# Hybrid block on one core: factors stored as a 129th column, shorter links around the recurrence

## Chip, core, metric

One core of a Trainium2 chip runs the whole program. The metric is the device time of one execution in microseconds (us). Three runs of the kernel before took 1865.89, 1868.79 and 1869.9 us, median 1868.79. Engines are named as in the profile: PE is TensorE, DVE is VectorE, ACT is ScalarE, POOL is GpSimd, SP is the engine whose queue issues almost all transfers.

## What is computed

The input x has 16 images of 56 x 56 tokens with 128 channels. Layer 0 adds windowed attention (7 x 7 windows, 4 heads, shifted) to x. Layer 1 reads each image as 3136 tokens t and adds two blocks, each after a layer norm over the channels:

```python
q = elu(q) + 1; k = elu(k) + 1
num = einsum('bti,btij->btj', q, cumsum(k v, axis=1))
den = einsum('bti,bti->bt', q, cumsum(k, axis=1)) + 1e-06
t = t + num / den                                   # linear attention

Wx = layernorm(t) @ W.T
Wx = (Wx - mean) * rsqrt(var + 1e-5) * gamma + beta   # over all tokens
def step(yt, wx_t):
    yt = sigmoid(wx_t + yt @ V.T)
    return yt, yt
t = t + scan(step, 0, Wx)                           # recurrence
```

## The kernel before

The program has three stages in one block, each engine with its own list of instructions in the order in which the code issues them; semaphores are the only order between engines. The first 780 us or so are windowed attention (`window_attention`), which the change does not touch.

**Linear attention** (`linear_attention`, line 618) goes through 196 units of 256 tokens (two chunks of 128). One Python loop over steps n gives each engine its part, each for another unit: at step n, PE makes queries and keys of unit n (line 781), turns tokens of n + 1 (767), adds up the key-value state of n - 2 (`outer`, 832), makes the numerators of n - 3 (846, 850) and the second moments of n - 8 (`moments`, 861). DVE divides and adds the residual (`attend`, 1083) into tn, the tokens t after the block, which waits for the numerators in the PSUM bank b_num. `numerators` waits on `attended`, since all units share that bank. At a later step DVE takes statistics of tn (`measure`, 1057, `aggregate`, 1069), and POOL turns the variance into the layer norm's factor with a power (`statistics`, 965 and 971). Each POOL row holds four values: two of a unit that enters and two of the unit that left seven units before. ACT scales tn by the factor (`scale_tokens`, 938), and the products of the scaled tokens are summed over all units in b_gram.

SP stores each unit's tn to the DRAM tensor t2 as soon as it is attended (`store`, 717 to 723). The factors are kept apart: POOL copies two columns per unit into the table ln2_rstd (`remember`, 976). A quarter of the table at a time (98 columns) is turned by PE (771, for the last quarter 1173), copied by ACT (1157), stored to the flat DRAM tensor (`store_table`, 1164) and read back with one row per segment (`load_table`, 1169). Three quarters go during the stage, at units 57, 106 and 155; the last one after the last unit.

**The recurrence** (`scan`, line 1319) cuts each image into 16 segments of 196 steps and runs all 256 segments side by side. Twelve warm-up steps (WARM) on the last tokens of each segment give a starting state for the segment behind it; then 196 kept steps. Tokens come in tiles tb of 2, 4, 6, 4, 10, 14, ... steps. The warm-up tiles of the first three quarters of the tokens are loaded early; the rest (`load_late`) after the last unit is stored. POOL multiplies a tile by its factors (`scale_tile`, 1189), PE turns it (1383), DVE copies it out (1426), and PE sums the input's product (1393) and the state's (1402), which ACT closes with a sigmoid (1461). From the first kept step on PE also turns the states back (1410) and DVE adds the residual (1445). Between step 11 and 12 DVE copies the end states one segment on (`hand`, 1436).

Between the two stages `normalise_weights` (1214) folds the normalisation over all tokens into the weights: DVE copies b_gram (1102), PE multiplies (1249), a chain of small DVE instructions with one power on POOL (1243) gives the scaled weights, which PE turns (1251) and DVE copies to fT (1238).

At the end `compare` (1253) checks that the handed-over states and the final ones agree to 5e-7, through a chain of single DVE instructions and one turn on PE, and writes a flag; if it were set, the kept steps would run again.

## Time and profile before

| what | value |
|---|---|
| median of three runs | 1868.79 us (1865.89 to 1869.9) |
| the profiled execution | 1865.68 us |
| its span, first to last instruction | 1863.6 us |
| granted TensorE clock, mean | 0.996 |
| PE busy | 1819.5 us, 98% of the span |
| DVE busy | 1524.8 us, 82% |
| ACT busy | 1216.4 us, 65% |
| POOL busy | 1014.2 us, 54% |
| DMA | 186.99 MB, 100 GB/s over the span |

The span stands inside the execution's own time; 2.1 us lie around it. Busy shares are averages over three stages. A wait is worth something only in a stretch where PE is not full, so the stretches and the timeline of the seams say more than the table.

### The profile page before, as it was taken

The page shows a single profiled execution, that of the slowest core. Times are in us where ns is not written, and L with a number is a line of the kernel's source. Part 1 is how long each engine was busy: PE and PEld are TensorE (multiplying, and loading weights), DVE is VectorE, ACT ScalarE, POOL GpSimd, SP SyncE. Part 2 cuts the span into 40 slices and gives each one's busy share as a digit, 9 for nine tenths or more (in the row PEclk, how much of TensorE's full clock was granted, in tenths as well). Part 3 has the DMA queues.
Part 4 walks back from the last instruction along what each step waited for, and adds up shares of the span by engine and source line. Part 5 has one row for each costly group of instructions (what it writes and reads, how often), then busy time and mean ns, then how long its engine had stood idle before and what let it go on. Part 6 is the DMA issues. An engine that isn't in the chain of part 4 may idle for free.

```text
span 1863.6 us, 57678 instructions
## 1 busy us (share of the span) xinstructions
PE 1819.5 (98%) x19572; PEld 1611.6 (86%) x19572; DVE 1524.8 (82%) x4707; ACT 1216.4 (65%) x3183; POOL 1014.2 (54%) x1177
## 2 busy tenths in 40 slices
PE   5999999999999999899999999999999998999998
PEld 4888888888888888799999999999999997788886
DVE  6888888888888888688888888888888886566665
ACT  4888888888888888566666666666666665333333
POOL 5888888888888888533333333333333434432331
PEclk9999999999999999999999999999999999999999
DMA  4333333333333332122222222222223222556543
GB/s 147 106 106 106 106 106 106 106 106 106 106 106 106 106 85 80 47 72 68 69 69 66 70 69 64 69 69 67 69 69 92 69 64 83 205 175 221 186 165 126
DMA packets 207875, 186.99 MB, mean 100 GB/s; under 512 B 14696, under 2 KB 191712, under 8 KB 207584
## 3 DMA queue, kind: packets, MB, share of 16 engines
q1 hardware_dynamic: 207008, 182.93, 32.7%
q8 instruction: 164, 2.69, 0.6%
q14 instruction: 127, 1.04, 0.2%
q10 hardware_dynamic: 576, 0.33, 0.1%
HBM read 105.93 MB, written 77.27 MB: 98 GB/s over the span
## 4 chain that ended last, share of the span: by engine, by line
PE 96%; DVE 1%; DMA 1%; ACT 0%; issue 0%; POOL 0%; SPq 0%; DVEq 0%; POOLq 0%; ACTq 0%
PE k_psum L781 9%; PE k_psum L336 7%; PE k_psum L286 6%; PE k_psum L279 6%; PE k_psum L304 6%; PE k_psum L351 5%; PE k_psum L320 5%; PE k_psum L1402 5%; PE k_psum L1393 5%; PE k_psum L832 5%; PE k_psum L846 5%; PE k_psum L793 5%; PE k_psum L850 5%; PE k_psum L816 5%; PE k_psum L861 5%; PE k_psum L270 4%
## 5 line engine op out<-in xcount | busy, mean ns | idle before, releaser
L965 POOL TENSOR_SCALAR la_spread<-la_mv 128x4 f32<-128x4 f32 x203 | 46.2, 228 | 481.6 <-DVE la_mv L1069 481.6
L587 POOL TENSOR_TENSOR wa_prob<-wa_prob,wa_peak 128x784 f32<-128x784 f32 x128 | 195.0, 1523 | 119.4 <-DVE wa_peak L469 119.4
L911 ACT ACTIVATE la_ve<-k_psum 128x256 f32<-128x256 f32 x196 | 75.6, 386 | 231.8 <-PE k_psum L793 231.8
L971 POOL TENSOR_TENSOR la_rstd<-la_spread,k_exponent 128x4 f32<-128x4 f32 x203 | 209.9, 1034 | 17.3 <-POOL la_spread L965 0.7
L1461 ACT ACTIVATE sc_y<-k_psum,sc_cols 128x256 f32<-128x256 f32 x208 | 98.6, 474 | 180.8 <-PE k_psum L1402 180.8
L781 PE MATMUL k_psum<-la_uT,la_wt 128*128 128x256 f32 x784 | 201.9, 380 | 0.0
L594 POOL TENSOR_TENSOR wa_prob<-wa_prob,wa_inv 128x784 f32<-128x784 f32 x128 | 195.1, 1525 | 11.3 <-DVE wa_inv L430 11.3
L1025 DVE SCALAR_TENSOR_TENSOR la_fqk<-k_psum,la_raised 128x512 f32<-128x512 f32 x196 | 135.6, 692 | 77.3 <-ACT la_raised L903 77.2
L1189 POOL TENSOR_TENSOR sc_ub<-sc_tb,sc_scan_rstd 128x3584 f32<-128x3584 f32 (+6 forms) x22 | 93.2, 4239 | 175.7 <-PE k_psum L1383 174.0
L461 DVE TENSOR_TENSOR wa_prob<-k_psum,wa_bias 128x784 f32<-128x784 f32 x128 | 124.9, 976 | 74.7 <-PE k_psum L304 74.7
L903 ACT ACTIVATE la_raised<-k_psum,la_minus_one 128x512 f32<-128x512 f32 x196 | 134.8, 688 | 42.9 <-PE k_psum L781 42.7
L517 ACT ACTIVATE wa_vb<-k_psum 49x256 f32<-49x256 f32 x256 | 97.0, 379 | 92.5 <-PE k_psum L286 90.9
L320 PEld LDWEIGHTS k_psum<-k_ident,wa_prob 113*128 113x128 f32 x1024 | 118.5, 142 | 43.5 <-issue 24.6
L498 ACT ACTIVATE wa_kb<-k_psum,wa_own 128x392 f32<-128x392 f32 x256 | 136.5, 584 | 27.7 <-PE k_psum L279 27.7
L846 PE MATMUL k_psum<-la_ve,la_aT 128*128 128x129 f32 x784 | 151.8, 276 | 0.9 <-DVE la_tn L1083 0.9
L832 PE MATMUL k_psum<-la_ve,la_kt 128*128 128x129 f32 (+1 forms) x768 | 150.7, 278 | 1.8 <-ACT la_state L927 1.6
L850 PE MATMUL k_psum<-la_state,la_fqk 128*128 128x129 f32 (+1 forms) x768 | 148.9, 275 | 0.0
L606 POOL TENSOR_TENSOR wa_xb<-wa_xw,wa_bout 112x384 f32<-112x384 f32 (+1 forms) x128 | 146.7, 1146 | 0.0
L336 PE MATMUL k_psum<-wa_pT,wa_vb 128*64 128x49 f32 x4096 | 146.5, 224 | 0.1
L529 ACT ACTIVATE wa_pT<-k_psum 128x452 f32<-128x452 f32 x256 | 140.2, 548 | 8.1 <-PE k_psum L320 5.0
L336 PEld LDWEIGHTS k_psum<-wa_pT,wa_vb 128*64 128x64 f32 x4096 | 130.0, 138 | 17.7 <-ACT wa_pT L529 0.5
L320 PE MATMUL k_psum<-k_ident,wa_prob 113*128 113x113 f32 x1024 | 142.3, 261 | 1.4 <-POOL wa_prob L594 1.4
(137 smaller groups left out, 5294.5 us busy)
## 6 DMA issues: line engine op xcount, KB each, us to landing
wa_xT<-in_x_cm SPq DMA_DIRECT2D x128, 196.0 KB, 3.3
la_xc<-x SPq DMA_DIRECT2D x196, 128.0 KB, 2.1
t<-la_tn SPq DMA_DIRECT2D x196, 128.0 KB, 2.1
sc_tb<-t SPq DMA_DIRECT2D x12, 1792.0 KB, 8.2
out<-sc_ob SPq DMA_DIRECT2D x12, 1792.0 KB, 13.1
wa_xw<-in_x_tok SPq DMA_DIRECT2D x64, 224.0 KB, 2.7
wa_xw<-in_x_tok SPq DMA_DIRECT2D x64, 168.0 KB, 2.3
x<-wa_y SPq DMA_DIRECT2D x64, 168.0 KB, 2.8
```

Of the source, the lines that this page charges most:

```text
L320: mm = nc.tensor.transpose(b_pt[:, q * LANES:(q + 1) * LANES], prob[0:LANES, k % S, hp, 2 * h + p].rearrange("p j c -> p (j c)"), ident[0: ...
L336: mm = nc.tensor.matmul(b_ot[64 * hp:64 * hp + 64, c:c + WIN], vb[:, k % S, h * 2 + w // 2, w % 2, hp].rearrange("p a b -> p (a b)"), pT[: ...
L498: last = nc.scalar.activation(kb[:, k % S, slot, :], b_k[:, 0:ROWTOK], ACT.Identity, scale=own[:, slot:slot + 1])
L529: nc.scalar.activation(pT[:, k % S, h].rearrange("p a b c -> p (a b c)"), b_pt[:, 0:4 * LANES], ACT.Copy).then_inc(p_out, 1)
L587: nc.gpsimd.tensor_tensor(s, s, peak[:, k % S, :].unsqueeze(2).broadcast_to([128, PAIRS * HEADS, WIN]), ALU.subtract).then_inc(lowered, 1)
L594: nc.gpsimd.tensor_tensor(s, s, inv[:, k % S, :].unsqueeze(2).broadcast_to([128, PAIRS * HEADS, WIN]), ALU.mult).then_inc(weighted, 1)
L606: nc.gpsimd.tensor_tensor(xb[:, k, 0:count], xw[:, k, 0:count], bout[:, :].unsqueeze(1).broadcast_to([CH, count, C]), ALU.add).then_inc(x_ ...
L781: mm = nc.tensor.matmul(b_qk[:, j * 2 * P:(j + 1) * 2 * P], wt[:, j * C:(j + 1) * C], uT[:, n % S, :], start=True, stop=True)
L832: nc.tensor.matmul(b_kv[:, 0:E], kt[part, n % S, a, :], ve[part, n % S, a, :], start=fresh, stop=True, skip_group_check=True).then_inc(kv_ ...
L846: mm = nc.tensor.matmul(b_num[:, a * E:(a + 1) * E], aT[:, n % S, a, :], ve[:, n % S, a, :], start=True, stop=begins(c), skip_group_check= ...
L850: mm = nc.tensor.matmul(b_num[0:p, a * E:(a + 1) * E], fqk[:, n % S, 0, a * P:a * P + p], state[:, c % S, :], start=False, stop=True, skip ...
L971: nc.gpsimd.tensor_tensor(rstd[:, n % S, :], spread[:, :], exponent[:, 0:4], ALU.pow).then_inc(rooted, 1)
```

## The change

- t2 gets 129 columns. POOL's `remember` writes the factor into the 129th column of tn instead of a table, and the store waits for that copy (`tabled`) in place of `attended`, one step later in SP's list. The tiles tb carry the column, and `scale_tile` multiplies by it. The table, its turns, copies, transfers and their waits are gone.
- The numerators of the last but one unit go to the bank b_v (`quotient_bank`), so those of the last unit wait for an attend one unit earlier.
- In the last seven rows, where no unit enters any more, POOL takes two columns instead of four.
- The moments are divided by their count when they are copied, so the chain of the weights loses two small links.
- The sigmoid of the last warm-up step writes straight into the shifted starting states; DVE's copy is gone and only its memset stays.
- The first subtraction of the comparison moves ahead of the last residual sum, reading y; the copy to final moves behind the flag.

```diff
-    t2 = nc.dram_tensor("t2", (B, T, C), F32, kind="Internal").ap()
+    t2 = nc.dram_tensor("t2", (B, T, C + 1), F32, kind="Internal").ap()
...
-        tn = sb("tn", [P, XS, 2, C])
+        tn = sb("tn", [P, XS, 2, E])
...
+        def quotient_bank(n):
+
+            return b_v if n == UNITS - 2 else b_num
...
                 def store(n):
                     if not inside(n, UNITS):
                         return
-                    sp.wait_ge(attended, n + 1)
+                    sp.wait_ge(tabled, n + 1)
                     sp.dma_start(rows(t2, n), tn[:, n % XS]).then_inc(stored[n % XS], 16)
...
                     load(n + 4)
-                    store(n - 4)
+                    store(n - 5)
...
-                ffn.store_table(sp, PARTS - 1)
-                ffn.load_table(sp, PARTS - 1)
...
-                    if n in TURN_AT:
-                        g = TURN_AT.index(n)
-                        pe.wait_ge(tabled, TURN_UNITS * (g + 1))
-                        mm = nc.tensor.transpose(b_u[0:TURN, 2 * P:3 * P], ln2_rstd[:, g * TURN:(g + 1) * TURN], ident[:, :])
...
-                    at_least(pe, attended, n)
+                    if n == UNITS - 2:
+                        pe.wait_ge(v_out, UNITS)
+                    else:
+                        at_least(pe, attended, n if n < UNITS - 1 else n - 1)
+                    held = quotient_bank(n)
...
-                    nc.gpsimd.tensor_scalar(spread[:, :], mv[:, n % S].rearrange("p l a m -> p (l a) m")[:, :, 1], LN_EPS, None,
+                    used = slice(0 if n < UNITS else 2, 4)
+                    nc.gpsimd.tensor_scalar(spread[:, used], mv[:, n % S].rearrange("p l a m -> p (l a) m")[:, used, 1], LN_EPS, None,
...
-                    nc.gpsimd.tensor_tensor(rstd[:, n % S, :], spread[:, :], exponent[:, 0:4], ALU.pow).then_inc(rooted, 1)
+                    nc.gpsimd.tensor_tensor(rstd[:, n % S, used], spread[:, used], exponent[:, used], ALU.pow).then_inc(rooted, 1)
...
-                        nc.gpsimd.tensor_copy(ln2_rstd[:, 2 * n:2 * n + 2], rstd[:, (n + AHEAD) % S, 2:4]).then_inc(tabled, 1)
+                        nc.gpsimd.tensor_copy(tn[:, n % XS, :, C:E], rstd[:, (n + AHEAD) % S, 2:4].unsqueeze(2)).then_inc(tabled, 1)
...
-                nc.vector.tensor_copy(gram[:, :], b_gram[:, 0:E]).then_inc(gram_done, 1)
+                nc.vector.tensor_scalar(gram[:, :], b_gram[:, 0:E], 1.0 / (B * T), None, ALU.mult).then_inc(gram_done, 1)
...
-        return self.nc.gpsimd.tensor_tensor(tiles["ub"][:, slot, groups, 0:size, :], tiles["tb"][:, j % 4, groups, 0:size, :],
-                                            self.rstd[:, groups, s:s + size].unsqueeze(3).broadcast_to([SEGP, count, size, C]), ALU.mult)
+        return self.nc.gpsimd.tensor_tensor(tiles["ub"][:, slot, groups, 0:size, :], tiles["tb"][:, j % 4, groups, 0:size, 0:C],
+                                            tiles["tb"][:, j % 4, groups, 0:size, C:C + 1].broadcast_to([SEGP, count, size, C]), ALU.mult)
...
-            nc.vector.memset(begins[:, :, 0:1], 0.0)
-            dve.wait_ge(y_made, t)
-            nc.vector.tensor_copy(begins[:, :, 1:SEGS], ends[:, :, 0:SEGS - 1]).then_inc(handed, 1)
+            nc.vector.memset(begins[:, :, 0:1], 0.0).then_inc(handed, 1)
...
+            if t == NT:
+                dve.wait_ge(y_made, NT)
+                if FIRST:
+                    ffn.measure_gap(y[:, (NT - 1) % 2, :]).then_inc(final_out, 1)
...
             residual(t - 1)
...
-            nc.scalar.activation(y[:, t % 2, :], b_state[t % 2][:, 0:COLS], ACT.Sigmoid, bias=ffn.shift_bn).then_inc(y_made, 1)
+            if t + 1 == WARMED:
+                begins = start[:, :].rearrange("p (b c) -> p b c", b=B)
+                ends = b_state[t % 2][:, 0:COLS].rearrange("p (b c) -> p b c", b=B)
+                nc.scalar.activation(begins[:, :, 1:SEGS], ends[:, :, 0:SEGS - 1], ACT.Sigmoid, bias=ffn.shift_bn).then_inc(y_made, 1)
```

How it moves instructions, at the two places where most of it lies. First SP's queue at the end of linear attention: the loads of x1 (la_xc), the stores of the last units (t<-la_tn), the late loads of the warm-up tiles and the first load of the scan (L1351, in the changed kernel L1316). Before:

```order
L717 DMA la_xc<-x 128x2x128 [waits la_attended]
L723 DMA t<-la_tn 128x2x128 [waits la_attended] x9
L1177 DMA sc_tb<-t 64x256 [waits la_stored4,la_stored5,la_stored3,la_stored6,la_stored2,la_stored7,la_stored1,la_stored0]
L1177 DMA sc_tb<-t 64x512
L1177 DMA sc_tb<-t 64x768
L1164 DMA rstd_flat<-sc_turned 98x128 [waits sc_table_out]
L1169 DMA sc_scan_rstd<-rstd_flat 64x196 [waits sc_flat_out]
L1343 UNCONDITIONAL_BRANCH
L1351 DMA sc_tb<-t 128x2x512
```

and in the changed kernel:

```order
L716 DMA la_xc<-x 128x2x128 [waits la_attended]
L722 DMA t<-la_tn 128x2x129 [waits la_tabled] x10
L1144 DMA sc_tb<-t 64x258 [waits la_stored4,la_stored5,la_stored3,la_stored6,la_stored2,la_stored7,la_stored1,la_stored0]
L1144 DMA sc_tb<-t 64x516
L1144 DMA sc_tb<-t 64x774
L1308 UNCONDITIONAL_BRANCH
L1316 DMA sc_tb<-t 128x2x516
```

The table's way out and back is gone between the late loads and the scan's first load, and one more store stands behind the last load of x1. Second PE at the same place, the numerators of the last two units (two pairs of products each) between the last sum of the state and the moments. Before:

```order
L832 MATMUL k_psum<-la_ve,la_kt 128x129 [waits la_kept,la_v_out,la_k_out]
L846 MATMUL k_psum<-la_ve,la_aT 128x129 [waits la_attended,la_kept,la_v_out,la_a_out]
L850 MATMUL k_psum<-la_state,la_fqk 128x129
L846 MATMUL k_psum<-la_ve,la_aT 128x129 [waits la_kept]
L850 MATMUL k_psum<-la_state,la_fqk 128x129
L861 MATMUL k_psum<-la_u2 128x129 [waits la_scaled]
L861 MATMUL k_psum<-la_u2 128x129
L846 MATMUL k_psum<-la_ve,la_aT 128x129 [waits la_attended,la_kept,la_v_out,la_a_out]
```

and in the changed kernel:

```order
L820 MATMUL k_psum<-la_ve,la_kt 128x129 [waits la_kept,la_v_out,la_k_out]
L838 MATMUL k_psum<-la_ve,la_aT 128x129 [waits la_v_out,la_kept,la_a_out]
L842 MATMUL k_psum<-la_state,la_fqk 128x129
L838 MATMUL k_psum<-la_ve,la_aT 128x129 [waits la_kept]
L842 MATMUL k_psum<-la_state,la_fqk 128x129
L853 MATMUL k_psum<-la_u2 128x129 [waits la_scaled]
L853 MATMUL k_psum<-la_u2 128x129
L838 MATMUL k_psum<-la_ve,la_aT 128x129 [waits la_attended,la_kept,la_v_out,la_a_out]
```

The order of the products is the same; the first numerators no longer wait for `attended`, and the wait of the second asks for one unit less.

## Rows read from the trace of the kernel before

**Rows 1.** The page, part 4: the chain that ended last, by engine.
```profile
PE 96%; DVE 1%; DMA 1%; ACT 0%; issue 0%; POOL 0%; SPq 0%; DVEq 0%; POOLq 0%; ACTq 0%
```
**Rows 2.** Stretches: length, busy PE, PEld, DVE, ACT, POOL, granted clock, DMA share, GB/s.
```profile
1000.00:1050.00 50.00, 50.00 (x397) 47.49 (x396) 42.29 (x199) 32.90 (x101) 18.35 (x38) 1.00 0.24 69
1575.80:1580.00 4.20, 0.47 (x1) 0.18 (x1) 2.27 (x11) 0.00 (x0) 1.17 (x3) 0.69 0.41 112
1580.00:1584.20 4.20, 3.97 (x12) 3.04 (x13) 1.27 (x3) 0.28 (x1) 3.75 (x2) 0.50 0.90 313
```
**Rows 3.** Timeline: start, us, engine, line, idle before; PE around the first table transpose.
```profile
1003.52 1.03 PE L781 MATMUL k_psum<-la_uT,la_wt 128*128 128x256 f32 x4
...
1007.62 1.03 PE L781 MATMUL k_psum<-la_uT,la_wt 128*128 128x256 f32 x4
...
1011.60 0.60 PE L781 MATMUL k_psum<-la_uT,la_wt 128*128 128x256 f32 x2
```
**Rows 4.** Timeline at the drain of linear attention: PE, DVE and POOL.
```profile
1568.39 0.49 DVE L1057 BATCH_NORM_STATS2 la_stats<-la_tn 128x6 f32<-128x128 f32 x2
...
1568.61 0.46 PE L846 MATMUL k_psum<-la_ve,la_aT 128*128 128x129 f32 x2 [0.88 <-DVE la_tn L1083]
...
1570.22 0.60 DVE L1083 SCALAR_TENSOR_TENSOR la_tn<-k_psum,la_rden,la_xc 128x128 f32<-128x128 f32 x2
...
1571.95 0.23 POOL L965 TENSOR_SCALAR la_spread<-la_mv 128x4 f32<-128x4 f32 x1
...
1573.35 0.19 POOL L976 COPY k_ln_rstd<-la_rstd 128x2 f32<-128x2 f32 x1
```
**Rows 5.** Chain of waits at the seam, 1570 to 1580: start, us, what.
```profile
1570.85 1.79 DMA t<-la_tn
...
1572.83 0.45 SPq L1177
...
1577.20 2.05 DMA sc_scan_rstd<-rstd_flat
...
1579.38 0.62 POOL sc_ub L1189
```
**Rows 6.** Timeline at the seam: the chain of the weights, and the first input product.
```profile
1574.89 0.29 DVE L1102 COPY k_gram<-k_psum 128x129 f32<-128x129 f32 x1 [1.87 <-PE k_psum L861]
...
1578.79 0.29 DVE L1238 COPY sc_fT<-k_psum 128x128 f32<-128x128 f32 x1
...
1581.35 1.19 PE L1393 MATMUL k_psum<-sc_uT,sc_fT 128*128 128x256 f32 x2 [0.18 <-DVE sc_uT L1426]
```
**Rows 7.** Timeline at the hand-over between warm-up and kept steps.
```profile
1597.85 0.48 ACT L1461 ACTIVATE sc_y<-k_psum,sc_cols 128x256 f32<-128x256 f32 x1 [0.79 <-PE k_psum L1402]
...
1598.35 1.07 DVE L1436 COPY sc_start<-sc_y 128x240 f32<-128x240 f32 x1 [0.66 <-ACT sc_y L1461]
...
1599.57 0.67 PE L1402 MATMUL k_psum<-sc_start,sc_vT 128*128 128x256 f32 x2 [1.11 <-DVE sc_start L1436]
...
1600.28 0.47 ACT L1461 ACTIVATE sc_y<-k_psum,sc_cols 128x256 f32<-128x256 f32 x1 [1.96 <-PE k_psum L1402]
...
1600.81 0.70 PE L1402 MATMUL k_psum<-sc_y,sc_vT 128*128 128x256 f32 x2
```
**Rows 8.** Timeline of DVE at the end.
```profile
1855.97 0.28 DVE L1453 COPY sc_final<-sc_y 128x256 f32<-128x256 f32 x1
...
1856.73 0.41 DVE L1272 TENSOR_TENSOR sc_gap<-sc_gap 128x240 f32<-128x240 f32 x1
```
**Rows 9.** Groups by line and shape: count, busy us, mean ns, idle before and its releaser.
```profile
L971 POOL TENSOR_TENSOR la_rstd<-la_spread,k_exponent 128x4 f32<-128x4 f32 x203 | 209.9, 1034 | 17.3 <-POOL la_spread L965 0.7
...
L911 ACT ACTIVATE la_ve<-k_psum 128x256 f32<-128x256 f32 x196 | 75.6, 386 | 231.8 <-PE k_psum L793 231.8
...
L918 ACT ACTIVATE la_kt<-k_psum 128x256 f32<-128x256 f32 x196 | 73.8, 377 | 0.0
...
L567 POOL TENSOR_TENSOR wa_rstd<-wa_variance,k_exponent 128x1 f32<-128x1 f32 x16 | 8.9, 556 | 7.4 <-DVE wa_variance L419 7.4
```

More of the change, by code:

```diff
@@ L615, in _, with linear_attention @@
                 pipeline(step, **run, following=linear["gpsimd"](pool), join=JOIN)
-def linear_attention(nc, ctx, x1, t2, attn_wt, attn_b, masks_d, ident, ones, exponent, ln2_rstd, gram, bank,
+def linear_attention(nc, ctx, x1, t2, attn_wt, attn_b, masks_d, ident, ones, exponent, gram, bank,
                      ffn, signals, ffn_data):
@@ L698, in linear_attention @@
         steps = range(-4, UNITS + 9)
-        TURN_AT = [TURN_UNITS * (g + 1) + 8 for g in range(PARTS - 1)]
-        EARLY_AT = TURN_AT[-1] + 6
+        EARLY = 3 * UNITS // 4
+        EARLY_AT = EARLY + 14
         if True:
@@ L937, in scale_tokens @@
                     for a in range(2):
-                        last = nc.scalar.activation(u2[:, n % S, a, 0:C], tn[:, n % XS, a, :], ACT.Copy, scale=rstd[:, row, 2 + a:3 + a])
+                        last = nc.scalar.activation(u2[:, n % S, a, 0:C], tn[:, n % XS, a, 0:C], ACT.Copy, scale=rstd[:, row, 2 + a:3 + a])
                     last.then_inc(scaled, 1)
@@ L1056, in measure @@
                             for a in range(2):
-                                last = nc.vector.bn_stats(stats[:, n % S, which, a, :], tile[:, m % XS, a, :])
+                                last = nc.vector.bn_stats(stats[:, n % S, which, a, :], tile[:, m % XS, a, 0:C])
                     last.then_inc(measured, 1)
@@ L1217, in normalise_weights @@
         E = C + 1
-        mean, spread, square_mean, var, root, scale = (cols[:, i:i + 1] for i in range(6))
+        lowered, spread, var, root, scale = (cols[:, i:i + 1] for i in range(5))
         counts = {}
@@ L1234, in _ @@
             self.link(dve, nc.vector.tensor_tensor(scale, self.bn_rstd[:, :], self.gb[:, 0:1], ALU.mult))
-            self.link(dve, nc.vector.tensor_tensor(cols[:, 7:8], mean, scale, ALU.mult))
-            nc.vector.tensor_tensor(self.shift_bn, self.gb[:, 1:2], cols[:, 7:8], ALU.subtract).then_inc(self.ready, 1)
+            nc.vector.scalar_tensor_tensor(self.shift_bn, scale, lowered, self.gb[:, 1:2], ALU.mult, ALU.add).then_inc(self.ready, 1)
             dve.wait_ge(self.pchain, 3)
@@ L1251, in _, with measure_gap @@
             nc.tensor.transpose(bank[1][:, 0:C], self.scaled[:, :], self.ident[:, :]).then_inc(self.pchain, 1)
+    def measure_gap(self, states):
+        ends = states.rearrange("p (b c) -> p b c", b=B)[:, :, 0:SEGS - 1]
+        begins = self.start[:, :].rearrange("p (b c) -> p b c", b=B)[:, :, 1:SEGS]
+        return self.nc.vector.tensor_tensor(self.gap[:, :, :], ends, begins, ALU.subtract)
     def compare(self, block, bank, final_out, flag, agree):
         nc = self.nc
-        start, final = self.start, self.final
         gap, worst, worst_row, flag_f = self.gap, self.worst, self.worst_row, self.flag_f
@@ L1268, in _ @@
             dve.wait_ge(final_out, 1)
-            ends = final[:, :].rearrange("p (b c) -> p b c", b=B)[:, :, 0:SEGS - 1]
-            begins = start[:, :].rearrange("p (b c) -> p b c", b=B)[:, :, 1:SEGS]
-            link(nc.vector.tensor_tensor(gap[:, :, :], ends, begins, ALU.subtract))
             link(nc.vector.tensor_tensor(gap[:, :, :], gap[:, :, :], gap[:, :, :], ALU.mult))
```

78 lines of the change are left out of this document (21 added, 57 removed).

## The prediction

> **What bounds the kernel now.** I read the time in stretches first, then the timeline where TensorE is not full, then the chain of waits there. The chain that ended last is 96% TensorE [rows 1], and in the linear-attention stage TensorE is busy 50.00 of 50 us [rows 2]. So an edit beside TensorE's stream is worth nothing there, and an edit that takes instructions out of it is worth their issue time. What is left to win lies at the seams. From about 1572 to 1584 us TensorE mostly waits: its row from 1575.8 to 1580.0 is busy 0.47 of 4.2 us, and from 1580.0 to 1584.2 it runs at a granted clock of 0.50, the 1.2 GHz level [rows 2]. There the last unit of attention drains, its table of factors goes to memory and back, and the recurrence starts. Two smaller seams follow: the hand-over between the warm-up steps and the kept steps, and the comparison at the end. The sum below is made against the profiled execution, 1865.68 us. It is the lowest of the four that are shown, 3.1 us under the median of 1868.79; I subtract the same microseconds from that median, because nothing in the change acts on what differs between runs. About 0.2%, 3.7 us, is what a measurement of this kernel can tell from no change.
>
> **The linear stage.** Three transposes of the table, one each at three units, leave TensorE. Around one of them queries-and-keys starts at 1003.52, 1007.62 and 1011.60, so that unit took 4.10 us where its neighbour took 3.98 [rows 3]: 0.12 us each, three times, **0.35 us**. The store of a unit now waits for POOL's copy and stands one unit later in SP's queue. Nothing queued behind it suffers: the next load on SP waits for an attend that ends after that copy, and the tn slot is needed eight units on. The two table transfers per part that left SP were never waited for here. I cost all that at nothing; the cover is TensorE's full stream.
>
> **The drain.** The last unit's numerators started at 1568.61 after TensorE had waited 0.88 us for the attend of the unit before, and the last attend followed 1.61 us behind, at 1570.22 [rows 4]. With unit 194's numerators in another bank that wait is gone, and they can start at 1567.73. DVE measures unit 194 until 1568.88 [rows 4] before it turns to them, which is about when they end; so I let the last attend begin 0.85 us earlier, at 1569.37. Bounds: nothing, if another wait holds the numerators, and 0.88.
> POOL's power for the last rows takes two columns instead of four. The rows give 1034 ns for four and 556 for one [rows 9], so two are 715 by the line between them, 0.32 less. POOL's step for the last row started with no idle before it, right behind the row before [rows 4], so both shortened powers count, but the second one only until DVE's numbers arrive; I take 0.57 for the pair, between 0 (a fixed cost) and 0.64. POOL's copy, which ended at 1573.54 [rows 4], should end at 1573.54 - 0.85 - 0.57 = 1572.12.
>
> **The seam.** Before, the store of the last unit left at 1570.85 and landed 1.79 us later, the late loads began at 1572.83, 0.19 after that, the table went out and came back until 1579.25, and POOL's first late scaling began at 1579.38 [rows 5]. Now the store waits for the copy: it leaves at 1572.15, that is 1.30 later. Landing 1.79, then 0.19, then one late load. I price that load at the 2.05 us that the table's load of similar size took [rows 5], and 0.13 to POOL: 1576.31. The way out and back of the table is gone. **The gain is 1579.38 - 1576.31 = 3.07 us.** The late store alone, without the shorter drain and powers, would leave 1.65.
> The transfers now have 129 columns, and no row shows such a row length. Below, they cost nothing more (0.8% more bytes); above, I let both double, 1.79 + 2.05 = 3.84 us. I take nothing, as the bytes are nearest to the old ones.
> The Trainium skill, DMA: Bandwidth & Descriptors, "How a descriptor splits into AXI transactions", says that a piece of memory which does not start on a 256-byte boundary is fetched from the boundary below, so a 512-byte row that was two transactions becomes three. With the engines' share of 0.24 over 3.98 us for two such transfers, as the first of rows 2 has it, an estimate by this page is 0.24 us more for the store and less for the load, and the sum would be about 4.6 rather than 4.9.
> What is late next? The weights, fT. From the copy of the moments at 1574.89 to the end of fT's copy at 1579.08 it is 4.19 us [rows 6]. The last power, the last scaling and so the copy of the moments come 0.85 + 0.57 = 1.42 earlier, so fT is ready by 1577.66 even if the link that this chain loses saves nothing. It is wanted by the first input product, which started at 1581.35 [rows 6], 3.07 earlier then: 1578.28. So the tokens stay last by 0.6 us, and the shortened chain of the weights is worth nothing beyond that.
>
> **The hand-over.** The sigmoid ends at 1598.33, DVE then copies for 1.07 us, and TensorE starts at 1599.57 [rows 7]. Now ScalarE writes the shifted states itself. In an ordinary step TensorE starts 0.06 us after the sigmoid (1600.28 + 0.47 to 1600.81), so it would start at 1598.39: **1.18 us**. The strided write of 240 elements is not in the trace. Nearest are ScalarE's writes of 256 elements, 377 ns packed and 386 into a pitch of 129 [rows 9], and at the other end DVE's 1.07 for the same pattern, which would leave 0.6.
>
> **The end.** The copy of final at 1855.97 and the subtraction leave the chain: 0.76 us to the squaring at 1856.73 [rows 8]. The subtraction now stands between the last two residual sums, which delays the last by about 0.1 (it fits the gap otherwise), and the copy comes back behind the flag with some 0.4, its 0.28 and two waits. **0.26 us**; bounds 0, if the last store of out ends the block, and 0.66.
>
> Sum: 0.35 + 3.07 + 1.18 + 0.26 = **4.9 us**. From the profiled 1865.7 that is 1860.8, from the median 1863.9. The forecast is 1863.9.
>
> **Rivals.**
> *The clock.* TensorE's first work after the gap ran at 1.2 GHz from 1580.0 to 1584.2, busy 3.97 us; before that it was busy 0.47 us since 1575.8 [rows 2]. Its first transposes come 3.07 earlier and the last moments 1.42, so the gap shrinks by some 1.6 us, and the clock may not fall, or may come back sooner. At full clock the 3.97 us would be about 2.0, and the first step waits for DVE in part; I take 1.7 us more gain: 1862.2. Against it: what TensorE does inside the gap stays as scattered as it is. The Trainium skill, TensorE: Matmul & The Clock Gate, Part 1, holds the low clock to be the default, which activity lifts; the low rows behind the gap here, at 0.50, agree.
> *The wide rows cost.* Store and late loads stand in series with nothing beside them. If 129 columns lengthen them by 2.0 us together, the gain is 2.9 and the time 1865.9. At 1.2 us the gain falls under what can be told from no change. For it: each row now begins off the old grid. Against it: 0.8% more bytes.
> *The drain does not shorten,* since the state's chain holds the last numerators, or the power has a fixed cost: less 1.42, gain 3.5, 1865.3.
> *Slower: DVE becomes the bound of the linear stage.* Its writes and statistics of tn get a pitch of 129. DVE is busy 42.29 of 50 us [rows 2], so 0.6 us a unit is free. If the four instructions on tn grow by more than that, every 0.1 us beyond costs 196 units x 0.1 = 19.6 us: at 0.73 us, 25 us, or 1889. Against it: ScalarE's 386 against 377 for that very pitch [rows 9].
>
> **How the numbers follow.** The forecast 0.50, the clock 0.17, the wide rows 0.21, the drain 0.08, DVE 0.04. Faster takes the first two and the mild part (0.03) of the wide rows, 0.70; same the rest of those and the drain, 0.26; slower 0.04. The range goes from the clock's 1862.2, less the 2 us by which single runs scatter, to 1867.5, about where both transfers double (a gain of 1.0, 1867.8): 1860.0 to 1867.5.
>
> **What would show it.** Right: no table transfer; the last attend near 1569.4 and POOL's first late scaling near 1576.3, counted from the same drain, 3.1 earlier; TensorE 0.06 after the shifted sigmoid; two-column powers near 0.7 us. Wrong: a store or late load landing over 1.2 us later than before, fT after the first token copy, a unit of the linear stage above 3.98 us, or a last numerator that still waits for attended.

## The result and the profile after

| | before | changed |
|---|---|---|
| median of 13 runs each, us | 1866.34 (1865.41 to 1869.9) | 1861.40 (1859.99 to 1864.57) |
| ratio, 95% interval | | 0.9971 [0.9964, 0.9978] |
| span of the profiled execution, us | 1863.6 | 1859.8 |
| first queries and keys of the linear stage to the flag, us | 1082.24 | 1076.79 |

The changed kernel is faster by 0.29%: 1866.34 times 0.0029 is 5.4 us, the interval 4.1 to 6.7, and the medians differ by 4.94. The spans differ by 3.8 only, for two reasons that the change does not touch: the linear stage began 0.44 us later in the second profile (776.91 and 777.35), and from the flag to the end of the span it took 4.45 us in the one and 5.66 in the other. That tail is 5.26 and 5.45 us in two experiments that end as the kernel before does, and 4.64 to 5.82 in those that end as the changed one, so a difference there says nothing. From the first queries and keys to the flag the traces differ by 5.45 us, and that is the distance that I split below.

Absolute times of two traces are not compared at the seam, since each has its own start. I count from the start of the last unit's queries and keys, a row that both kernels have, and call it the mark. The two rows stand here in the timelines of TensorE, before and changed.

```profile
1559.93 1.03 PE L781 MATMUL k_psum<-la_uT,la_wt 128*128 128x256 f32 x4
```
```profile
1559.98 1.03 PE L769 MATMUL k_psum<-la_uT,la_wt 128*128 128x256 f32 x4
```

The drain and the seam of the changed kernel, from its timeline:

```profile
1567.62 0.39 PE L838 MATMUL k_psum<-la_ve,la_aT 128*128 128x129 f32 x2
...
1569.27 0.60 DVE L1070 SCALAR_TENSOR_TENSOR la_tn<-k_psum,la_rden,la_xc 128x128 f32<-128x128 f32 x2
...
1571.08 0.72 POOL L957 TENSOR_TENSOR la_rstd<-la_spread,k_exponent 128x2 f32<-128x2 f32 x1
...
1571.86 0.19 POOL L962 COPY la_tn<-la_rstd 128x2 f32<-128x2 f32 x1
...
1576.63 0.55 DVE L1198 TENSOR_TENSOR sc_cols<-sc_bn_rstd,sc_gb 128x1 f32<-128x1 f32 x1
...
1577.36 0.28 DVE L1201 COPY sc_fT<-k_psum 128x128 f32<-128x128 f32 x1
...
1577.95 0.85 DVE L1389 COPY sc_uT<-k_psum 128x256 f32<-128x256 f32 x2 [0.31 <-PE k_psum L1346]
...
1578.52 1.19 PE L1356 MATMUL k_psum<-sc_uT,sc_fT 128*128 128x256 f32 x2 [0.18 <-DVE sc_uT L1389]
...
1581.09 0.47 ACT L1430 ACTIVATE sc_y<-k_psum,sc_cols 128x256 f32<-128x256 f32 x1 [7.06 <-PE k_psum L1365]
```

and its chain of waits there (start, us, what):

```profile
1572.07 2.12 DMA t<-la_tn
...
1574.38 2.11 DMA sc_tb<-t
...
1576.56 0.62 POOL sc_ub L1156
```

The last attend is 9.29 us behind the mark, where it was 10.29 [rows 4]; POOL's last copy ends at 12.07, before at 13.61. The way of the table out and back [rows 5] is gone, and the first late scaling comes at 16.58 instead of 19.45. The store lands 2.12 us after it leaves; the 512-byte rows took 1.79. fT is ready at 1577.64, ahead of the first token copy at 1577.95: the tokens are still last.

The page's part 4 now leads with another engine:

```profile
PE 55%; issue 27%; POOL 16%; DVE 1%; DMA 1%; POOLq 0%; ACT 0%; SPq 0%; DVEq 0%; ACTq 0%
```

This is not a new bound. The chain is followed back from the last factor, whose last link is now POOL's copy, and from there to the instruction before it on POOL, through the whole linear stage; POOL was idle for 482.6 us in all ahead of the 203 instructions of one line of it (L951), and a unit of TensorE still takes 3.98 us.

The hand-over, from the timeline:

```profile
1594.98 0.46 ACT L1428 ACTIVATE sc_start<-k_psum,sc_cols 128x240 f32<-128x240 f32 x1 [0.79 <-PE k_psum L1365]
...
1595.50 0.70 PE L1365 MATMUL k_psum<-sc_start,sc_vT 128*128 128x256 f32 x2
```

TensorE starts 0.52 us after the start of that sigmoid, 0.06 after its end, where it was 1.72 [rows 7]. The end:

```profile
1851.58 0.42 DVE L1405 TENSOR_TENSOR sc_ob<-k_psum,sc_tb 128x256 f32<-128x256 f32 x1
1851.92 0.40 DVE L1236 TENSOR_TENSOR sc_gap<-sc_gap 128x240 f32<-128x240 f32 x1
...
1854.00 0.14 DVE L1242 CAST k_flag<-sc_flag_f 1x1 int32<-1x1 f32 x1
1854.18 0.30 DVE L1243 COPY sc_final<-sc_y 128x256 f32<-128x256 f32 x1
```

The flag is written 2.14 us behind the end of the last residual sum, where it was 3.10:

```profile
1855.63 0.42 DVE L1445 TENSOR_TENSOR sc_ob<-k_psum,sc_tb 128x256 f32<-128x256 f32 x1 [0.36 <-PE k_psum L1410]
...
1859.01 0.14 DVE L1278 CAST k_flag<-sc_flag_f 1x1 int32<-1x1 f32 x1
```

The stretches around the seam (columns as in rows 2) show the clock:

```profile
1572.00:1574.00 2.00, 0.97 (x6) 0.78 (x6) 0.37 (x2) 1.97 (x4) 0.04 (x1) 1.00 0.28 82
1574.00:1576.00 2.00, 0.23 (x2) 0.04 (x1) 1.11 (x5) 0.03 (x1) 0.40 (x1) 0.59 0.13 31
1577.20:1581.20 4.00, 3.79 (x11) 2.89 (x12) 1.69 (x5) 0.11 (x1) 3.29 (x2) 0.50 0.97 324
1581.20:1585.00 3.80, 3.80 (x20) 2.98 (x19) 1.27 (x3) 1.43 (x4) 1.11 (x2) 1.00 1.00 378
```

The granted clock falls in the gap, in which TensorE is busy 0.23 of 2 us, stays at 0.50, the 1.2 GHz level, while the first steps run from 1577.2 to 1581.2, and is at 1.00 behind that. Before it was the same some 3 us later [rows 2].

### The profile page after: what moved, and what is told of

It is laid out like the page before. It is cut to its first block, busy times and chain, and to the rows that moved or that the text cites. A ratio compares the mean times of both kernels' runs of the same rounds, so it can differ in the third digit from the quotient of the medians.

```text
span 1859.8 us, 57651 instructions
## 1 busy us (share of the span) xinstructions
PE 1818.6 (98%) x19568; PEld 1611.0 (87%) x19568; DVE 1523.4 (82%) x4704; ACT 1214.2 (65%) x3179; POOL 1010.3 (54%) x1177
## 3 DMA queue, kind: packets, MB, share of 16 engines
q8 instruction: 164, 2.69, 0.6%
q14 instruction: 128, 1.05, 0.2%
## 4 chain that ended last, share of the span: by engine, by line
PE 55%; issue 27%; POOL 16%; DVE 1%; DMA 1%; POOLq 0%; ACT 0%; SPq 0%; DVEq 0%; ACTq 0%
POOL la_rstd L957 11%; PE k_psum L331 7%; PE k_psum L281 6%; PE k_psum L274 6%; PE k_psum L299 6%; PE k_psum L315 5%; PE k_psum L346 5%; PE k_psum L1365 5%; PE k_psum L1356 5%; PE k_psum L265 4%; POOL la_spread L951 3%; PE k_psum L1346 2%; PE k_psum L1373 2%; POOL la_tn L962 2%; POOLq L40 0%
## 5 line engine op out<-in xcount | busy, mean ns | idle before, releaser
L951 POOL TENSOR_SCALAR la_spread<-la_mv 128x4 f32<-128x4 f32 (+1 forms) x203 | 45.8, 226 | 482.6 <-DVE la_mv L1055 482.5
L957 POOL TENSOR_TENSOR la_rstd<-la_spread,k_exponent 128x4 f32<-128x4 f32 (+1 forms) x203 | 207.5, 1022 | 17.2 <-POOL la_spread L951 0.4
L1156 POOL TENSOR_TENSOR sc_ub<-sc_tb 128x3584 f32<-128x3584 f32 (+6 forms) x22 | 92.8, 4222 | 173.6 <-PE k_psum L1346 172.4
```

Of the source, the lines that this page charges most:

```text
L957: nc.gpsimd.tensor_tensor(rstd[:, n % S, used], spread[:, used], exponent[:, used], ALU.pow).then_inc(rooted, 1)
```

## The experiments

u_ takes something out of the changed kernel, b_ puts one thing into the kernel before, x_ goes beyond the change. u_bank, u_bank_pow, b_wide and u_turn_chain ran once each (1863.20, 1864.65, 1867.40 and 1862.55 us), so of these only the distances in the trace are read. One table holds what the traces gave, in us from the mark; the load is the first late load of tokens.

| | last copy ends | store lands after | load lands after | first late scaling | fT ready | first sigmoid |
|---|---|---|---|---|---|---|
| before | 13.61 | 1.79 | | 19.45 | 19.15 | 23.99 |
| b_hand | 13.62 | 1.80 | | 19.78 | 19.17 | 24.32 |
| b_wide | 13.60 | 2.04 | | 19.97 | 19.15 | 24.50 |
| changed | 12.07 | 2.12 | 2.11 | 16.58 | 17.66 | 21.11 |
| u_hand | 12.07 | 2.18 | 2.19 | 16.72 | 17.55 | 21.25 |
| u_bank | 13.07 | 2.10 | 2.16 | 17.60 | 18.68 | 22.13 |
| u_bank_pow | 13.70 | 2.29 | 2.26 | 18.54 | 19.62 | 23.08 |
| u_turn_chain | 12.07 | 2.21 | 2.17 | 16.73 | 17.95 | 21.27 |
| x_end | 12.07 | 2.27 | 2.25 | 16.87 | 17.70 | 21.40 |
| x_clock | 12.07 | 2.11 | 2.67 | 17.14 | 17.34 | 20.61 |
| x_warm | 12.08 | 2.12 | 2.78 | 17.16 | 17.34 | 20.29 |
| x_short | 12.08 | 2.14 | 2.34 | 16.73 | 17.56 | 21.10 |

**u_hand: the hand-over alone undone.**

```diff
-            nc.vector.memset(begins[:, :, 0:1], 0.0).then_inc(handed, 1)
+            nc.vector.memset(begins[:, :, 0:1], 0.0)
+            dve.wait_ge(y_made, t)
+            nc.vector.tensor_copy(begins[:, :, 1:SEGS], ends[:, :, 0:SEGS - 1]).then_inc(handed, 1)
...
-            if t + 1 == WARMED:
+            if False:
```

> The changed kernel with the hand-over put back to VectorE: ScalarE writes the last warm-up states as in every step, and VectorE copies them, shifted, into start. My theory (the hand-over is a link of its own on the path, worth 1.2 us): from the start of the last warm-up sigmoid to TensorE's product with start 1.7 us again instead of 0.52, everything behind it 1.2 us later, so about 1862.6 us against the changed kernel's 1861.4, and all distances ahead of it as in the changed kernel. Rival (the recurrence has slack there, as the steps behind it wait for something else): the distance grows by 1.2 us but the first kept steps catch up, and the last residual sum is less than 0.5 us later.

Measured 1862.75 us, ratio 0.9975 [0.9965, 0.9984], which can't be told from the changed kernel's 0.9971 [0.9964, 0.9978]; the trace can. Sigmoid to product is 1.71 us, and the last residual sum stands 272.09 us behind the first sigmoid, where the changed kernel has 270.91: 1.18 us later, all of it kept to the end. The recurrence has no slack that takes it up. From u_hand's timeline:

```profile
1594.39 0.47 ACT L1433 ACTIVATE sc_y<-k_psum,sc_cols 128x256 f32<-128x256 f32 x1 [0.79 <-PE k_psum L1365]
1594.90 1.06 DVE L1399 COPY sc_start<-sc_y 128x240 f32<-128x240 f32 x1 [0.66 <-ACT sc_y L1433]
...
1596.10 0.67 PE L1365 MATMUL k_psum<-sc_start,sc_vT 128*128 128x256 f32 x2 [1.10 <-DVE sc_start L1399]
```

**b_hand: the hand-over alone done**, the reverse of that edit in the kernel before.

> The kernel before with one edit alone: ScalarE writes the last warm-up states, shifted, into start, and VectorE only clears the first columns. My theory: TensorE's product with start begins 0.52 us after that sigmoid instead of 1.72, and all behind it is 1.2 us earlier; about 1.2 us less than the kernel before, at the edge of what the comparison can tell. Its last store of 512-byte rows is a second look at that landing: 1.8 us again, if the 2.04 to 2.29 us of the six kernels with 516-byte rows come from the row length, and over 2.0 if 1.79 was chance. Its end is that of the kernel before: the flag 3.1 us behind the last residual sum.

Sigmoid to product 0.51 us, and 1.23 us gained from the first sigmoid to that product. The time, 1865.60 against 1867.12 us, ratio 0.9996 [0.9987, 1.0005], can't tell it from no change: this step is shown by the trace alone. The store of 512-byte rows landed after 1.80 us. The flag came 2.91 us behind the last residual sum, not the 3.1 that I expected.

**u_bank: the second bank undone.**

```diff
-            return b_v if n == UNITS - 2 else b_num
+            return b_num
...
-                    if n == UNITS - 2:
-                        pe.wait_ge(v_out, UNITS)
-                    else:
-                        at_least(pe, attended, n if n < UNITS - 1 else n - 1)
+                    at_least(pe, attended, n)
```

> The changed kernel with unit 194's numerators in the old bank, so that the last unit's numerators wait for the attend of unit 194 again. Distances are counted from the start of the last unit's queries and keys. My theory (the bank is worth 0.85 us, all of it on the path of the last factor): the last attend starts at 10.2 to 10.3 us as in the kernel before, not at 9.3; the store of the last unit leaves 0.85 to 1.0 later (about 13.0 instead of 12.1) and so does the first late scaling (about 17.5 instead of 16.6). Rival (POOL's powers for the rows before are the path, and the attend has slack under them): the store leaves less than 0.4 later.

The last attend is back at 10.29 us, the copy's end and the late scaling are 1.00 and 1.02 later: all of the bank's gain reaches the first late scaling. Behind the first sigmoid u_bank loses another 0.82 us: the last residual sum stands 271.73 us behind it, as in u_bank_pow, where the changed kernel has 270.91. In u_bank, whose first sigmoid starts at 1581.88, the granted clock is still at 0.50 behind it, and TensorE, full in both, gets through fewer products than in the changed kernel, whose first sigmoid starts at 1581.09 (u_bank, changed):

```profile
1582.00:1584.00 2.00, 2.00 (x7) 1.62 (x6) 0.42 (x1) 0.40 (x2) 0.32 (x1) 0.50 1.04 419
```
```profile
1582.00:1584.00 2.00, 2.00 (x12) 1.57 (x10) 0.70 (x2) 0.85 (x2) 0.00 (x0) 1.00 0.98 371
```

So by these rows it counts how far the low clock reaches into the first steps, and the time of this single run doesn't price the bank. No run takes this part alone.

**u_bank_pow: bank and two-column powers undone**, with `used = slice(0, 4)` beside the edit above.

> The changed kernel with the old bank and with all four columns in the last powers: what is left of the seam's change is the table's round trip gone and the store that waits for the last factor. My prediction's working put this version's gain at the first late scaling at 1.65 us against the kernel before (0.35 less if the wider rows keep the landing of 2.1 us): the first late scaling at 17.8 to 18.2 us from the start of the last unit's queries and keys, where the kernel before has 19.4 and the changed one 16.6. Rival (the powers are not on the path, the bank is everything): about 17.5, as with the bank alone put back.

The first late scaling came at 18.54 us, outside what I expected: the powers cost 0.63 us more than with the bank alone, as my theory had it, but of the 1.65 us that I had left for the store and the table only 0.91 remain. From this kernel's chain:

```profile
1574.13 2.29 DMA t<-la_tn
...
1576.61 2.26 DMA sc_tb<-t
```

That is 0.50 on the store's 1.79 and 0.21 on the load's 2.05. The 2.05 belongs to the table's load, however. The first late load of tokens lands after 2.1 us with 512-byte rows (the kernel before, b_hand) and with 516-byte rows (b_wide, the changed kernel), so a price of the longer row is shown for the store only.

**b_wide: rows of 129 columns alone**, in the kernel before.

```diff
-    t2 = nc.dram_tensor("t2", (B, T, C), F32, kind="Internal").ap()
+    t2 = nc.dram_tensor("t2", (B, T, C + 1), F32, kind="Internal").ap()
...
-        tn = sb("tn", [P, XS, 2, C])
+        tn = sb("tn", [P, XS, 2, E])
```

> The kernel before, with its table, but with rows of 129 columns in tn, t2 and tb; the 129th column holds ones and is not used. It does the wide rows alone. My theory (516-byte rows cost a few tenths of a us per small transfer and nothing in the stage): the last unit's store lands 2.0 to 2.2 us after it leaves, against 1.79 in the kernel before; the late loads end before the table's as they did, so that the first late scaling comes at most 0.4 us later than the 19.4 us from the start of the last unit's queries and keys, and a unit of the linear stage stays at 3.98 us. Rival (the wide rows cost nothing, and the 2.12 us of the changed kernel come from what else is under way when its store leaves): 1.8 us. Rival (wide rows are dear): store and late load over 1 us longer together.

From its chain, with the table still on its way out and back:

```profile
1571.09 2.04 DMA t<-la_tn
...
1575.10 2.81 DMA rstd_flat<-sc_turned
1577.92 2.08 DMA sc_scan_rstd<-rstd_flat
```

The store leaves from the same place as before and lands 0.25 us later. The late scaling is 0.52 later, more than the 0.4 that I allowed: the table's store took 2.81 us, where it took 2.58 before. Its rows are the same in both kernels, and b_hand's took 2.92, so that part is scatter. A unit of the linear stage takes 3.98 to 3.99 us. Ten stores of 516-byte rows landed after 2.04 to 2.29 us, two of 512-byte rows after 1.79 and 1.80. The 196 stores of the stage say the same, by the pages of the kernel before, b_wide and the changed kernel (last column: median us to landing):

```profile
t<-la_tn SPq DMA_DIRECT2D x196, 128.0 KB, 2.1
```
```profile
t<-la_tn SPq DMA_DIRECT2D x196, 129.0 KB, 2.5
```
```profile
t<-la_tn SPq DMA_DIRECT2D x196, 129.0 KB, 2.2
```

In the same place of the queue the longer row costs 0.4 us there. The changed kernel's stores stand elsewhere in the queue and cost only 0.1 more than the old ones, so the place counts beside the row. The Trainium skill, DMA: Bandwidth & Descriptors, "How a descriptor splits into AXI transactions", has a piece that does not start on a 256-byte boundary fetched from the boundary below. The prediction's estimate by that page was 0.24 us more for the store, and the last store of b_wide, with 0.25, agrees. Whether the grid or the four bytes more do it wasn't tried apart.

**u_turn_chain: the three transposes and the old chain of the weights put back**, two places far apart. The spare transposes turn another tile, and nothing copies or moves what they leave.

```diff
+                    if n in (57, 106, 155):
+                        mm = nc.tensor.transpose(b_u[0:98, 2 * P:3 * P], wt[:, 0:98], ident[:, :])
...
-            self.link(dve, nc.vector.scalar_tensor_tensor(var, bank[0][:, C:E], lowered, spread, ALU.mult, ALU.add))
+            self.link(dve, nc.vector.tensor_tensor(square_mean, mean, mean, ALU.mult))
+            self.link(dve, nc.vector.scalar_tensor_tensor(var, spread, 1.0 / (B * T), square_mean, ALU.mult, ALU.subtract))
```

> The changed kernel with two parts put back that lie far apart: one spare transpose of 98 columns in units 57, 106 and 155 of the linear stage, where the table's transposes stood, and the old chain of the weights (the scale in later links, a link more for the square of the mean and one for the shift). My theory: such a unit takes 4.10 us where its neighbours take 3.98, so the stage from its first to its last queries and keys is 0.3 to 0.4 us longer; fT ends 0.3 to 0.7 us later, still before the copy of the first tokens, and the first late scaling, the first sigmoid and all behind them stand where they were, but for the 0.3 us by which the store and the late load scatter. Rival (the shorter chain is worth what it saves): the first sigmoid later by as much as fT.

Such a unit took 4.10 us:

```profile
1000.69 1.03 PE L771 MATMUL k_psum<-la_uT,la_wt 128*128 128x256 f32 x4
...
1004.67 1.03 PE L771 MATMUL k_psum<-la_uT,la_wt 128*128 128x256 f32 x4
...
1008.77 1.03 PE L771 MATMUL k_psum<-la_uT,la_wt 128*128 128x256 f32 x4
```

The stage took 783.58 us against 782.63, more than the 0.36 of three units; 0.56 of it sits in a single unit at 1433.28, which took 4.54 us where units around it take 3.98, in a place that the edit does not touch. fT was ready 0.29 us later, and the first sigmoid came 0.16 later, just as much as the late scaling (0.15). The shorter chain of the weights is worth nothing while the tokens are last.

**x_end: the copy behind the flag left out.**

```diff
-            nc.vector.tensor_copy(self.final[:, :], self.tiles["y"][:, (WARM + STEPS - 1) % 2, :])
```

> The changed kernel without the copy of the last states behind the flag (it leaves out what only a repeated pass would read). My theory (VectorE's copy is the last to end, 0.34 us behind the flag): the span ends 0.3 us earlier, counted from the last residual sum. Rival (the last store of the output, which leaves at about the last residual sum and lands some 2.2 us later, ends the block anyway): no difference over 0.1 us.

1862.04 us, ratio 0.9973 [0.9964, 0.9982]. From the flag to the end of the span it took 5.64 us with the copy gone and 5.66 with it. As that tail scatters by a us from run to run, SyncE's own waits at the end of the block are the better witness. Of the changed kernel:

```profile
SPq L1322 <- DMA out<-sc_ob: 1.8, 1, 1.8
SPq L84 <- PEq L84: 0.2, 1, 0.2
```

and of the kernel before:

```profile
SPq L1357 <- DMA out<-sc_ob: 1.7, 1, 1.7
SPq L89 <- PEq L89: 1.1, 1, 1.1
```

SyncE, once the last store has landed, waited 1.1 us for the others before and now waits 0.2, with the copy as in x_end without it: the copy costs nothing, and my theory of it fell. The shorter comparison counts almost in full, and the store is next in line, 0.2 us away. The rival's result held, though the store doesn't quite end the block.

**x_clock: spare products in TensorE's gaps.** Sixteen in all, on a bank that nothing reads.

```diff
+                    if n >= UNITS - 2:
+                        nc.tensor.matmul(b_at[:, 0:C], ident[:, :], wt[:, 0:C], start=True, stop=True)
+                        nc.tensor.matmul(b_at[:, 0:C], ident[:, :], wt[:, 0:C], start=True, stop=True)
...
+            for _ in range(10):
+                nc.tensor.matmul(bank[3][:, 0:C], self.ident[:, :], self.ident[:, :], start=True, stop=True)
             pe.wait_ge(self.chain, counts["scaled"])
```

> The changed kernel with 16 spare 128-column products on TensorE (identity times identity or weights, into a bank that nothing reads) in the gaps of the seam: two ahead of each of the last two moments, two ahead of the product of the weights, ten behind it. Rival of the prediction (the low clock is a price of the gap, worth 1.7 us): the granted clock stays at 1.00 from 1570 to 1585, the stretch from the first token transpose to the first sigmoid shrinks from 3.9 us to about 2.2, and the time falls by about 1.7 us. My theory (the clock falls with TensorE's idleness, but what starts behind the gap also waits for POOL's second scaling and VectorE's copies): the clock stays up, and the stretch shrinks by 0.7 to 1.5 us. It fails if the spare products are run at half speed and hold up the transpose of the weights.

1860.76 us, ratio 0.9970 [0.9958, 0.9982]. The granted clock stayed at 1.00, and first token transpose to first sigmoid took 2.81 us instead of 3.86:

```profile
1574.00:1579.40 5.40, 4.25 (x32) 3.64 (x32) 2.39 (x10) 1.63 (x3) 1.16 (x2) 1.00 0.23 62
1579.40:1582.20 2.80, 2.29 (x12) 1.61 (x13) 1.18 (x3) 0.00 (x0) 1.50 (x2) 1.00 0.99 297
```

Only half of that arrives: the first sigmoid is 0.50 earlier than in the changed kernel. Both late tiles come later here. The first load took 2.67 us and its scaling starts 0.56 later; the second took 3.6 instead of 2.9 and its scaling starts 0.69 later, at 18.54 us from the mark. It is the second that TensorE waits for. My theory's size held, the prediction's 1.7 did not. The Trainium skill, TensorE: Matmul & The Clock Gate, Part 1, takes the low clock for the default, which activity lifts; this run agrees.

**x_warm: the same, and the second late load on ScalarE's queue.** SyncE's wait for the last unit's store also goes behind its seven others.

```diff
-                for j in range(len(WARM_PLAN)):
+                for j in (0, 2):
                     ffn.load_late(sp, ffn.tiles, signals, j)
...
+                ffn.load_late(act, ffn.tiles, signals, 1)
```

> The changed kernel with the spare products that held the clock up, and with two shorter steps ahead of the tokens: the wait for the store of the last unit stands last of the eight waits for stores (three waits of 0.06 us each stood behind it), and ScalarE's queue issues the second late load beside SP's first. My theory (with the clock up, the second late tile is what the first sigmoid waits for): POOL scales the second late tile right behind the first, without the 0.8 us of idling, and the first sigmoid comes 1.0 to 1.8 us earlier than in the changed kernel; about 1860 us, 1.4 us under the changed kernel. Rival (the loads share what moves them, and two at a time land later): no earlier than with the clock alone, 0.5 us under the changed kernel.

1861.32 us, ratio 0.9968 [0.9956, 0.9980]. POOL scales the second tile without idling behind the first, transpose to sigmoid takes 2.46 us, and the first sigmoid is 0.82 earlier than in the changed kernel, less than the 1.0 that I had as the least. The stretches show the clock:

```profile
1574.00:1577.50 3.50, 2.51 (x21) 2.12 (x19) 2.08 (x9) 0.00 (x0) 1.21 (x3) 1.00 0.47 114
1577.50:1580.00 2.50, 2.10 (x12) 1.72 (x13) 1.18 (x3) 0.03 (x1) 2.29 (x2) 1.00 0.93 301
```

**x_short: x_warm with three spare products behind the product of the weights instead of ten.**

> The last of these kernels with three spare products behind the product of the weights instead of ten, so that TensorE is idle for some 1.8 us while the late loads are under way. In both kernels with ten the first late load took 2.67 and 2.78 us, in the others 2.11 to 2.26. If TensorE's spare work is what holds that load up, it lands in 2.1 to 2.3 us again and the first late scaling comes at 16.6 us from the start of the last unit's queries and keys, not 17.16; if the clock then stays up as well, the first sigmoid comes at about 19.8 us, where the changed kernel has 21.1. If chance or the second queue's load holds it up, it stays at 2.6 to 2.8. If the clock falls, the stretch from the first token transpose to the first sigmoid is some 3.3 us or more again instead of 2.5, and the ten products were needed.

1861.90 us, ratio 0.9974 [0.9964, 0.9985]. The load took 2.34 us, between the two, so what lengthens it is not settled. The clock fell, TensorE being idle for 1.75 us ahead of the weights' transpose, and transpose to sigmoid took 3.71 us: three are too few. Numbers between three and ten weren't tried.

```profile
1576.00:1577.00 1.00, 0.33 (x1) 0.14 (x1) 0.93 (x4) 0.00 (x0) 0.57 (x1) 1.00 1.03 268
1577.00:1578.00 1.00, 0.91 (x4) 0.71 (x4) 0.44 (x3) 0.00 (x0) 0.93 (x2) 0.50 0.84 261
```

**x_direct: the last tokens from tn straight into tb.**

```diff
+            sp.dma_start(tiles["tb"][p:p + 1, j, 1, 0:size, :], unit[at:at + size, a, :]).then_inc(signals[f"loaded{j}"], 16)
...
-                stored_through(UNITS)
+                stored_through(UNITS - 1)
```

> The changed kernel with a shorter way for the last tokens: the last twelve rows of the last two segments, the only late ones that lie in the last unit, go from tn straight into tb, as soon as the last factor is written and without the way through memory, and the other 62 segments are loaded once unit 194 is stored; POOL scales the first late tile ahead of the power of the weights. My theory (the store's landing of 2.1 us is on the path, and behind it the weights come next, 0.7 us later): the first late scaling 1.0 to 1.6 us earlier, and the first sigmoid 0.5 to 0.9 us earlier, since fT then ends last. Rival (late loads of the tokens cost what they did, or the small direct transfers are slow): the first late scaling less than 0.5 us earlier.

1872.99 us, ratio 1.0033 [1.0020, 1.0047]: slower than the kernel before. From its chain:

```profile
1573.47 0.71 SPq L1161
...
1576.88 0.67 SPq L1161
...
1578.34 4.38 DMA sc_tb<-t
...
1582.78 0.61 POOL sc_ub L1166
1583.39 0.51 POOL sc_bn_rstd L1340
```

The six small transfers hold SyncE for 0.57 to 0.72 us each, 4.1 us together, and the store and the late loads queue behind them; the first late load then lands 4.38 us after it leaves, and the power of the weights, which I had put behind the first scaling, is late with it. The first late scaling comes at 21.48 us, the first sigmoid at 27.92. My theory fell; the rival's slow transfers are what the trace shows, at a far higher price than it named. Behind the first sigmoid another 4.21 us go by the last residual sum (275.12 against 270.91): TensorE waits 2.69 us for the third late tile, and the granted clock falls a second time, to 0.50 from 1598 to 1600. Why the load of 62 segments took 4.38 us was not tried apart.

**x_both: the spare products and the direct way together.**

> Both of these edits together. If the clock stays up and the tokens come early, the gains add up but for what fT holds: the first sigmoid 1.5 to 2.5 us earlier than in the changed kernel, about 1859.4 us. If one of them only moves the wait to the other, no more than the better one alone.

1872.57 us, ratio 1.0033 [1.0021, 1.0045]; the first sigmoid at 27.64 us. The direct way decides it.

By the trace x_warm is 0.81 us ahead of the changed kernel at the flag, counted from the mark; the times, 1861.32 and 1861.40, can't tell them apart.

## Why the prediction was right, and where its terms were off

The direction, the place and the size of the whole were right: 4.9 us predicted, 4.94 between the medians, 5.45 in the trace. That the forecast was 1863.9 and the time 1861.40 lies in the base: the median of three runs, 1868.79, stood 2.45 us over that of thirteen. That the medians differ by just the 4.9 is luck: their interval goes from 4.1 to 6.7 us, and behind the total the terms are off in both directions, the seam by 0.20 too much and the end by 0.70 too little.

| step | predicted, us | trace, us |
|---|---|---|
| linear stage | 0.35 | 0.39 |
| seam, to the first late scaling | 3.07 | 2.87 |
| from there to the sigmoid of the hand-over | 0 | 0.05 |
| hand-over | 1.18 | 1.20 |
| recurrence behind it | 0 | -0.02 |
| end, to the flag | 0.26 | 0.96 |
| sum | 4.9 | 5.45 |

- **Linear stage:** right in mechanism. Three units of 4.10 us [rows 3] are gone, and u_turn_chain brings them back, 0.12 us each. The 0.39 between the two traces is no confirmation of the size: over ten traces without the table the stage took 782.63 to 783.37 us, median 782.77, over three with it 782.99 to 783.03. Attends and statistics with the pitch of 129 take 335 and 282 ns on average against 331 and 276, far from making VectorE the bound.
- **Drain:** 0.85 predicted for the bank, 1.00 measured: the numerators started 1.04 earlier, counted from the mark (8.68 us behind it before [rows 4], 7.64 now), where I had allowed for 0.88. VectorE takes them up as soon as it has measured unit 194, as predicted. The powers: 721 ns for two columns against the 715 of the line between 1034 and 556 [rows 9], and u_bank_pow less u_bank gives 0.63 for the pair against 0.57.
- **Seam:** the step that failed is "I take nothing, as the bytes are nearest to the old ones". The store of 516-byte rows takes 0.25 to 0.50 us longer, 0.33 in the profiled run, which ate the 0.12 that the drain brought more. The load at 2.11 was priced at 2.05, the table's; the load of tokens took 2.1 before, too. The rival of wide rows was the right mechanism at a sixth of its price.
- **Tokens last:** right, by 0.88 us from fT to the first input product, where I had 0.6; u_turn_chain shows that the weights' chain has slack.
- **The clock:** as forecast it fell and came back late. The rival's price was too high for the changed kernel: 1.05 us of the stretch in x_clock, 1.40 with the second load moved too, not 1.7. u_bank's 0.82 us show what it can cost beside that when it lasts into the first steps. With the clock up TensorE waits for others there: in x_clock the third token transpose starts at 1581.24, 0.06 us after POOL's second tile ends.
- **Hand-over:** right in mechanism and size, from both sides (u_hand, b_hand).
- **End:** the other step that failed. I charged 0.4 us for the copy behind the flag and 0.1 for the subtraction between the residual sums. Neither is on the path: x_end shows the first, and the last residual sum starts 0.03 us behind its turn on TensorE, before 0.04, with the subtraction ahead of it. The 0.76 of the two removed links came in full. The other 0.2 lie between the squaring and the flag, in links that the change left alone: 2.42 us before and 2.22 now, but 2.23 in b_hand and 2.70 in b_wide, so this is scatter. Against b_hand's 2.91 us from the last residual sum to the flag the gain is 0.77. Either figure is past my upper bound of 0.66, which already leaves the copy out.

## What to carry to other kernels

A link in a serial stretch counts in full, on whichever engine it is, and work that runs beside the stretch counts nothing: price a seam link by link and ask of each whether the next one waits for it, the copies behind the last flag included. Where two transfers stand in series with nothing beside them, a row a little longer than the old one needs a price of its own, from a run rather than from the bytes. A shorter way for a few rows can cost more in the queue that issues it than it saves: count the issues and what stands behind them.

## What the runs showed of the hardware

- VectorE's product of two one-column operands took 0.55 us in the changed kernel, beside POOL's scaling, and 0.16 in x_clock and x_warm, where POOL was idle then; in x_short the link after it ran beside POOL and took 0.50 us, where it takes 0.22 in the changed kernel. Both slow ones end with POOL's scaling, to within 0.02 us. The Trainium skill, SBUF — State Buffer, "SBUF: two separate sides", has a VectorE instruction with two operands in SBUF and a GpSimd instruction that reads SBUF block each other; these rows agree.
- Issuing a DMA of 2 to 6 rows into one partition held SyncE for 0.57 to 0.72 us, no less than a late load into 64 partitions (0.45 [rows 5] to 0.60).
- With ten spare products on TensorE while the late loads were under way the first of them landed after 2.67 and 2.78 us, with three after 2.34, with none after 2.11 to 2.26. These are two, one and six single transfers. With the ten, SyncE was also held for 1.49 and 1.43 us by its next issue, which takes 0.59 in the changed kernel and in x_short. What does it stays open.
